# Row-strip spreads and whole-quad add and relu in the edge stage of a graph and mixture-of-experts kernel

## Chip, cores and metric

One core of one Trainium2 chip. The metric is the device time of one execution in microseconds. A profiled execution also leaves a trace; its span is the time from the first to the last traced instruction.

## What is computed

The reference normalises 6250 node rows of 256 features, runs a message-passing layer over 206,250 edges beside a linear-attention layer, adds both to the rows, and then runs a mixture of eight experts. The change lies in the message passing. For each edge (rows[e], cols[e]) and each of two directions:

```python
def _coo_sum(rows, cols, msg_in, msg_out):
    msg_vect = jax.nn.relu(msg_in[rows] + msg_out[cols])
    return jnp.zeros_like(msg_out).at[rows].add(msg_vect)
```

The edges come sorted by target node. The two directions are computed together as 512 columns (two times 256).

## The kernel before, in words

The kernel runs stages one behind the other: `project` (normalise, four projections, tables in DRAM, index columns), `edges` (the message passing, and the attention's key-value products as a side job), `general` (a fallback that does not run here), `nodes`, `route`, `experts`, `finish`. The change touches a little of `project` and the core of `edges`.

**How the edges are tiled.** The edges form 1616 tiles of 128. Four streams (NS = 4) of 404 tiles run side by side; a *quad* is one tile of each of the four streams, so there are 404 quads. Four quads (WQ = 4, numbered c = 0 to 3) make a *window step* i; there are 101 of them. In one window step each stream works on one window of 32 target nodes (W = 32).

**What one quad costs, by engine.**
- GpSimd (POOL, line 791): four indirect DMAs, each gathering 128 rows of the gather table (2304 bytes) into `gb[:, c, s, :]`. It waits first until the quad that used this buffer four quads earlier has been summed (`s_sum`, line 787).
- TensorE (PE), `spread` (lines 1085 to 1096): brings the target's projection to each edge, as a matmul of a 0/1 matrix `hotT` with the window's rows `win`. Those rows are kept as three bf16 parts whose sum is the fp32 value, stacked as 96 rows (32 nodes by 3 parts), so that one matmul with 96 contraction rows adds the parts: four matmuls of 512 columns a quad, one for each stream, into the four banks of `p_bc`. They go in two halves of two, each waiting until the addition of the same half of the quad before has read `p_bc` (line 1092).
- VectorE (DVE), `add` (lines 860 to 867): `gb += p_bc`, in two instructions of 1024 columns, each waiting for its half of the spread. The gather is waited for in line 862.
- ScalarE (ACT), `relu` (lines 1022 to 1027): two instructions of 1024 columns, each behind its half of the addition.
- PE, `sums` (lines 1098 to 1118): four fp32 matmuls (each seen as two in the trace) with 32 output rows each, into four strips of 32 partitions of `p_win`. They wait for both relus of the quad. Behind the fourth quad comes the *carry* (line 1114), a matmul of the last window's result.
- DVE, `mirrored` (lines 869 to 877): a check on duplicate edges, and in single quads one-hot matrices (`onehot` line 842, `spreader` line 851, which makes `hotT` from `rows`, a copy of the relative target numbers in 96 partitions), index copies and `carry`'s shift matrix (line 857).

**The order on each engine** is written out by hand in the `step` functions (lines 782, 958, 1069, 1159) and holds for all windows. On PE a step issues `spread` of the quad, then `sums` of the quad *before*, then the side job's matmul. On DVE: the side job's piece, `add`, the quad's own extra, `mirrored`. On ACT: `relu`, in quad 1 the copy of the last window out of PSUM (`evict`, line 1037), then the side job's piece.

**The side job.** In the first 50 window steps (`gather_kv`, the *first half* below) it computes one tile of keys and values: in quad 0 PE multiplies (line 1128, behind the sums of quad 3 of the window before); ahead of the add of quad 1 DVE reduces and centres (lines 911 to 913), then ACT squares (line 1050, behind the relu of quad 1 and `evict`), ahead of the add of quad 2 DVE reduces the squares (line 916); ACT takes a root (line 1053, behind the relu of quad 2), and DVE scales (lines 920 to 928) ahead of the add of quad 3. In the other 51 window steps (`use_kv`, the *second half*) it is one PE product in quad 0 (line 1156) and two DVE instructions ahead of the add of quad 1 (lines 953 and 955); the last of the 51 has none.

**Loads.** SP loads a window's rows (line 722, four transfers), `rows` (line 728, one broadcast transfer of 96 partitions by 4 KB), clears (line 733) and stores (line 744).

In `project`, ACT stores the relative target numbers to DRAM in the order quad, stream, edge, in 16 pieces (lines 364 to 370), and DVE makes a column with the partition number divided by three (lines 460 to 462).

The halves, as the kernel writes them on ACT:

```python
for r in range(2):
    u = slice(2 * r, 2 * r + 2)
    act.wait_ge(s_add, 2 * q + r + 1)
    S.activation(gb[:, c, u, 0:2 * D], gb[:, c, u, 0:2 * D], ACT.Relu).then_inc(s_relu, 1)
```

Of the kernel before, what the change touches and what calls it, by code (L numbers as in the profile page):

```python
# [14 lines left out]
D = 256  # L15
# [6 lines left out]
NS = 4  # L22
# [25 lines left out]
def graph_moe_kernel(nc, a, out):  # L48

    ctx = ExitStack()  # L50
    with ctx:
# [18 lines left out]
        tabs.rel = dram("relrows", [NQ, NS, 128], BF16)  # L70
# [13 lines left out]
        with ExitStack() as scope:  # L84
            ix = Index()
            ix.src = sb(scope, "src_c", [128, NT], I16)
            ix.dst = sb(scope, "dst_c", [128, NT], I16)
            ix.rel = sb(scope, "rel_c", [128, NT], BF16)
            ix.base_i = sb(scope, "base_i", [128, NW], I32)
            ix.base = sb(scope, "base_f", [128, NW])  # L90
            ix.ones = sb(scope, "ones_sq", [128, 128])
            ix.iota = sb(scope, "iota32", [128, W])
            ix.third = sb(scope, "third", [128, 1])
            ix.diff = sb(scope, "diff", [128, 128])
            ix.delta = sb(scope, "delta", [128, NWS])
            ix.bnd = sb(scope, "bnd", [128, 128])
            ix.sidx = sb(scope, "sidx", [128, NSC], I32)
            ix.bad = sb(scope, "bad", [1, 1], I32)

            project(nc, a, sem, sb, ps, tabs, ident, upper, pcol_i, pcol, x_sb, keep, ix)  # L100
            edges(nc, a, sem, sb, ps, tabs, msum, buf, ident, x_sb, keep, ix)
            general(nc, sem, sb, ps, tabs, msum, ident, upper, pcol, ix)
# [35 lines left out]
def project(nc, a, sem, sb, ps, tabs, ident, upper, pcol_i, pcol, x_sb, keep, ix):  # L138
# [7 lines left out]
    with ExitStack() as st:  # L146
# [143 lines left out]
        def _(pool):  # L290
# [33 lines left out]
            for t in range(TT):  # L324
                if t == FREE:
                    pool.wait_ge(s_rowd, 16 * 19)
                    pool.wait_ge(s_recd, 16 * 3)
# [12 lines left out]
        def _(act):  # L340
# [23 lines left out]
            rq = tabs.rel.rearrange("q s e -> s q e")  # L364
            for s in range(NS):
                lo, hi = s * NQ, (s + 1) * NQ
                for g in range(lo // 128, (hi - 1) // 128 + 1):
                    u, v = max(lo, g * 128), min(hi, g * 128 + 128)
                    act.dma_start(rq[s, u - lo:v - lo, :], relrow[u - g * 128:v - g * 128, g, :]
                                  ).then_inc(s_rowd, 16)  # L370
# [36 lines left out]
        def _(dve):  # L407
# [52 lines left out]
            link(V.tensor_single_scalar(col_i[:, 0:1], pcol_i[:, :], 171, ALU.mult))  # L460
            link(V.tensor_single_scalar(col_i[:, 0:1], col_i[:, 0:1], 9, ALU.logical_shift_right))
            link(V.tensor_copy(ix.third[:, :], col_i[:, 0:1]))
            link(V.tensor_single_scalar(col_i[:, 1:2], pcol_i[:, :], W - 1, ALU.bitwise_and))
            link(V.tensor_copy(junk[:, :], col_i[:, 1:2]))
# [120 lines left out]
def edges(nc, a, sem, sb, ps, tabs, msum, buf, ident, x_sb, keep, ix):  # L585
# [8 lines left out]
    with ExitStack() as st:  # L594
# [42 lines left out]
        hotT = sb(st, "hotT", [3 * W, 2, WQ * NS * 128], BF16)  # L637
        rows = sb(st, "rows", [3 * W, WQ * NS * 128], BF16)
        win = sb(st, "win", [3 * W, 2, NS, 2 * D], BF16)
# [72 lines left out]
        def _(sp):  # L712
# [3 lines left out]
            def load(i, b):  # L716
# [4 lines left out]
                for s in range(NS):  # L721
                    sp.dma_start(win[:, b, s, :],
                                 tabs.window[bass.ds(firsts[s], W), :, :].rearrange("r k d -> (r k) d")
                                 ).then_inc(s_win[b], 16)
                if past(i, 1):
                    sp.wait_ge(s_hotT, i)
                    sp.sem_inc(s_turn)
                sp.dma_start(rows[:, :], tabs.rel[bass.ds(WQ * i, WQ), :, :].rearrange("q s e -> (q s e)")
                             .unsqueeze(0).to_broadcast([3 * W, WQ * NS * 128])).then_inc(s_rows, 16)
# [97 lines left out]
        def _(dve):  # L827
# [19 lines left out]
            def spreader(i, b):  # L847
                dve.wait_ge(s_rows, 16 * i + 16)
                if past(i, 2):
                    dve.wait_ge(s_exp, 8 * i - 8)  # L850
                V.tensor_scalar(hotT[:, b, :], rows[:, :], ix.third[0:3 * W, :], None, ALU.is_equal
# [8 lines left out]
            def add(i, j, c):  # L860
                q = WQ * i + c
                dve.wait_ge(s_g[c], 64 * i + 64)
                for r in range(2):
                    u = slice(2 * r, 2 * r + 2)
                    dve.wait_ge(s_exp, 2 * q + r + 1)
                    V.tensor_tensor(gb[:, c, u, 0:2 * D], gb[:, c, u, 0:2 * D], p_bc[:, u, :], ALU.add  # L866
                                    ).then_inc(s_add, 1)
# [150 lines left out]
        def _(act):  # L1018
# [3 lines left out]
            def relu(i, c):  # L1022
                q = WQ * i + c
                for r in range(2):
                    u = slice(2 * r, 2 * r + 2)
                    act.wait_ge(s_add, 2 * q + r + 1)
                    S.activation(gb[:, c, u, 0:2 * D], gb[:, c, u, 0:2 * D], ACT.Relu).then_inc(s_relu, 1)  # L1027
# [54 lines left out]
        def _(pe):  # L1082
            T = nc.tensor

            def spread(i, j, b, c):
                q = WQ * i + c
                for r in range(2):
                    if c == 0 and r == 0:
                        pe.wait_ge(s_hotT, i + 1)
                        pe.wait_ge(s_win[b], 64 * j + 64)  # L1090
                    if c or past(i, 1):
                        pe.wait_ge(s_add, 2 * q - 1 + r)
                    for u in (2 * r, 2 * r + 1):
                        at = (c * NS + u) * 128
                        last = T.matmul(p_bc[:, u, :], hotT[:, b, at:at + 128], win[:, b, u, :], start=True, stop=True)  # L1095
                    last.then_inc(s_exp, 1)

            def sums(i, j, b, c):
                q = WQ * i + c
                pe.wait_ge(s_relu, 2 * q + 2)  # L1100
# [848 lines left out]
```

## Time and profile before

| | |
|---|---|
| median of 3 runs | 3319.58 us (3317.58 to 3324.6) |
| the profiled execution's own time | 3321.48 us |
| its span | 3319.8 us |
| busy: PE matmul, DVE, ACT, POOL | 72%, 67%, 40%, 56% of the span |
| edge stage: gathers (line 791) issued | from 273.7 to 2446.9 us |
| mean granted TensorE clock | 0.788 of 2.4 GHz |

A busy share is an average over stages with different limits. The edge stage is nearly two thirds of the span, so what counts is what sets the length of a window step there. A row of the view by lines gives, after the tiles, shapes and count, the busy time and the mean of one instruction in ns, then the idle time of the engine just before these instructions and what ended it. A row of the timeline gives start, duration, engine, line and operation, how many instructions were merged into it, and in brackets the idle time before it with what ended that.

### The profile page before, as it was taken

The numbers are of one execution on the slowest core, as the hardware profiler recorded it, in microseconds if no ns is written. First come the engines' busy times: TensorE is split into PE (matmuls) and PEld (weight loads), VectorE is DVE, ScalarE is ACT, GpSimd is POOL, SyncE is SP. The second block draws the span as 40 slices with busy tenths as digits, with TensorE's granted clock in tenths as the row PEclk, the third lists the DMA queues.
The fourth block names the chain that finished last, engine by engine and source line by source line (L and its number), as shares of the span: only waits on it lengthen the run. The fifth ranks groups of instructions, "written<-read, shape, count | busy, mean of one in ns | idle before, by whom it ended". The sixth has DMA issues, their size and how long they took to land. (4 is left out here: it accounts for less than half of the span.)

```text
span 3319.8 us, 43565 instructions
## 1 busy us (share of the span) xinstructions
PE 2404.4 (72%) x8792; PEld 890.3 (27%) x8792; DVE 2225.2 (67%) x4418; ACT 1311.8 (40%) x1843; POOL 1847.8 (56%) x1949
## 2 busy tenths in 40 slices
PE   2994777777777877766676766666759808999980
PEld 1441111111111211111111111111117705576650
DVE  4895889998998888868888888666746631010108
ACT  1652444444444444434444444444425501212115
POOL 2624666666666676767777777777744360000006
PEclk7996677667667676787888888878769958999995
DMA  6657888888888898879999999999952241212105
GB/s 168 207 177 218 263 258 262 270 254 265 264 265 255 263 272 252 274 241 294 291 290 292 289 290 291 292 292 291 290 168 78 63 120 58 81 65 92 52 31 149
DMA packets 308207, 712.69 MB, mean 215 GB/s; under 512 B 76729, under 2 KB 151667, under 8 KB 305722
## 3 DMA queue, kind: packets, MB, share of 16 engines
q0 software_dynamic: 145120, 502.25, 48.0%
q1 hardware_dynamic: 143498, 203.56, 21.4%
q10 hardware_dynamic: 19526, 6.16, 0.8%
q8 instruction: 25, 0.41, 0.0%
q14 instruction: 38, 0.30, 0.0%
HBM read 617.52 MB, written 94.14 MB: 214 GB/s over the span
## 5 line engine op out<-in xcount | busy, mean ns | idle before, releaser
L791 POOL DMA_INDIRECT gb<-gtab,gidx x1616 | 1553.1, 961 | 641.3 <-issue 486.3
L1027 ACT ACTIVATE gb<-gb 128x1024 f32<-128x1024 f32 x808 | 854.0, 1057 | 1213.2 <-DVE gb L866 1183.2
L866 DVE TENSOR_TENSOR gb<-gb,p_bc 128x1024 f32<-128x1024 f32 x808 | 947.9, 1214 | 227.1 <-DMA gb<-gtab,gidx 218.5
L1095 PE MATMUL p_bc<-win,hotT 96*128 96x512 bf16 x1616 | 624.8, 490 | 461.6 <-DVE gb L866 421.1
L1107 PE MATMUL p_win<-gb,edge_hot 128*32 128x512 f32 x3232 | 596.2, 820 | 86.4 <-ACT gb L1027 78.4
L1095 PEld LDWEIGHTS p_bc<-win,hotT 96*128 96x128 bf16 x1616 | 115.5, 104 | 1077.2 <-DVE gb L866 980.0
L875 DVE SCALAR_TENSOR_TENSOR equal<-gb,p_op 128x512 bf16<-128x512 int16 x404 | 273.2, 676 | 0.0
L1734 POOL DMA_DIRECT2D ybuf<-y x8 | 4.4, 546 | 474.0 <-DVE y L1778 474.0
L1748 ACT ACTIVATE hT<-p_hid,b1c 128x512 f32<-128x512 f32 x128 | 88.0, 687 | 448.4 <-PE p_hid L1807 448.4
L1819 PE MATMUL p_y<-w,hT 128*128 128x256 f32 x1024 | 222.4, 379 | 0.8 <-ACT hT L1748 0.8
L1807 PE MATMUL p_hid<-tokT,w 128*128 128x512 f32 x512 | 221.1, 592 | 0.9 <-DVE tokT L1770 0.9
L1819 PEld LDWEIGHTS p_y<-w,hT 128*128 128x128 f32 x1024 | 193.9, 190 | 27.6 <-ACT hT L1748 1.6
L571 PE MATMUL p_col<-w,xT 128*125 128x512 f32 x400 | 182.3, 599 | 0.0
L1778 DVE TENSOR_TENSOR y<-p_y,b 128x256 f32<-128x256 f32 x64 | 27.2, 425 | 220.5 <-PE p_y L1819 220.5
L895 DVE SCALAR_TENSOR_TENSOR same<-p_op,key_f 128x404 bf16<-128x404 f32 x256 | 147.4, 576 | 34.5 <-DVE same L895 34.5
L1107 PEld LDWEIGHTS p_win<-gb,edge_hot 128*32 128x32 f32 x3232 | 72.2, 123 | 356.5 <-ACT gb L1027 340.5
L1114 PE MATMUL p_win<-wres,shift 128*128 128x512 f32 x200 | 147.6, 827 | 0.0
L1765 DVE COPY b1c<-b1T 128x8 f32<-128x8 f32 (+1 forms) x8 | 1.4, 171 | 195.7 <-ACT hT L1748 195.6
L1807 PEld LDWEIGHTS p_hid<-tokT,w 128*128 128x128 f32 x512 | 97.2, 190 | 120.2 <-issue 119.8
L1128 PE MATMUL p_kv<-wkv,edge_xc 128*125 128x512 f32 x200 | 113.9, 699 | 16.2 <-DMA lnb<-in_L_mix_ln_v_b 16.1
L1512 PE MATMUL p_h<-wo,mT 128*125 128x256 f32 x400 | 102.5, 400 | 2.8 <-ACT mT L1484 2.0
L1419 POOL TENSOR_TENSOR xw<-keep,bh 125x256 f32<-125x256 f32 x50 | 36.4, 728 | 111.0 <-DVE x L1441 93.6
(250 smaller groups left out, 2411.0 us busy)
## 6 DMA issues: line engine op xcount, KB each, us to landing
win<-wtab SPq DMA_DIRECT2D x404, 96.0 KB
rows<-relrows SPq DMA_DIRECT2D x101, 384.0 KB
gb<-gtab,gidx POOLq DMA_INDIRECT x1616, 5.8
msum<-wres SPq DMA_DIRECT2D x388, 64.0 KB
wtab<-ws SPq DMA_DIRECT2D x50, 336.0 KB
w<-in_L_ffn_w SPq DMA_DIRECT2D x16, 1024.0 KB, 9.5
gtab<-gs SPq DMA_DIRECT2D x50, 224.0 KB
nparts<-msum SPq DMA_DIRECT2D x50, 224.0 KB
```

Of the source, the lines that this page charges most:

```text
L571: last = nc.tensor.matmul(pt[0:P, s % 2, :], xT[:, s % 2, k, :], w[:, k, c * D:(c + 2) * D], start=(k == 0), stop=(k == 1))
L791: pool.indirect_dma_start(gb[:, c, s, :], None, tabs.gather, bass.IndirectOffsetOnAxis(gidx[:, b, s, c:c + 1], 0)).then_inc(s_g[c], 16)
L866: V.tensor_tensor(gb[:, c, u, 0:2 * D], gb[:, c, u, 0:2 * D], p_bc[:, u, :], ALU.add).then_inc(s_add, 1)
L875: V.scalar_tensor_tensor(equal[:, :, :], listed[:, c, :, :], 0.0, own_p[:, b, :, c:c + 1].to_broadcast([128, NS, NB]), ALU.add, ALU.is_equ ...
L895: V.scalar_tensor_tensor(same[:, 0:CUT], key_p, 0.0, key[:, bass.ds(off + (h * CUT + 1), CUT)], ALU.add, ALU.is_equal, accum_out=sacc[:, b ...
L1027: S.activation(gb[:, c, u, 0:2 * D], gb[:, c, u, 0:2 * D], ACT.Relu).then_inc(s_relu, 1)
L1095: last = T.matmul(p_bc[:, u, :], hotT[:, b, at:at + 128], win[:, b, u, :], start=True, stop=True)
L1107: last = T.matmul(p_win[u * W:(u + 1) * W, b, :], hot[:, b, u, c, :], gb[:, c, u, 0:2 * D], start=(c == 0), stop=final)
L1114: last = T.matmul(p_win[:, b, :], shift[:, :], wres[:, 1 - b, :], start=False, stop=not end)
L1128: last = T.matmul(p_kv[0:P, :], xc[:, k, :], wkv[:, k, :], start=(k == 0), stop=(k == 1))
L1807: last = nc.tensor.matmul(p_h[:, g % 4, :], w1[:, b, k, f * 128:(f + 1) * 128], tokT[:, k, half * 512:(half + 1) * 512], start=(k == 0), s ...
L1819: last = nc.tensor.matmul(p_y[:, j % 2, 0:D], hT[:, f, j * 128:(j + 1) * 128], w2[:, b, f, :], start=(f == 0), stop=(f == F - 1))
```

## The change

`hotT`, `rows` and `win` use all 128 partitions as four strips of 32, one for each stream. A stream's window lies in its strip as 32 partitions with the three parts side by side. A spread is now three matmuls a stream with 32 contraction rows each, accumulated in `p_bc`: twelve a quad, ordered by part and then by strip, in place of four with 96 rows. `hotT` shrinks from 96 by 2048 to 128 by 512, and so does `rows`, which comes in four transfers in place of one. The addition and the relu of a quad become one instruction of 2048 columns each; the next spread waits for the whole addition, the sums for the whole relu. The column that `rows` is compared with becomes the partition number modulo 32, and the DRAM table of relative target numbers is stored in plain order in two pieces in place of 16.

```diff
-        tabs.rel = dram("relrows", [NQ, NS, 128], BF16)
+        tabs.rel = dram("relrows", [NT, 128], BF16)
...
-                    pool.wait_ge(s_rowd, 16 * 19)
+                    pool.wait_ge(s_rowd, 16 * 5)
...
-            rq = tabs.rel.rearrange("q s e -> s q e")
-            for s in range(NS):
-                lo, hi = s * NQ, (s + 1) * NQ
-                for g in range(lo // 128, (hi - 1) // 128 + 1):
-                    u, v = max(lo, g * 128), min(hi, g * 128 + 128)
-                    act.dma_start(rq[s, u - lo:v - lo, :], relrow[u - g * 128:v - g * 128, g, :]
-                                  ).then_inc(s_rowd, 16)
+            act.dma_start(tabs.rel[0:whole, :].rearrange("(g r) e -> r g e", r=128), relrow[:, 0:RG - 1, :]
+                          ).then_inc(s_rowd, 16)
+            act.dma_start(tabs.rel[whole:NT, :], relrow[0:NT - whole, RG - 1, :]).then_inc(s_rowd, 16)
...
-            link(V.tensor_single_scalar(col_i[:, 0:1], pcol_i[:, :], 171, ALU.mult))
-            link(V.tensor_single_scalar(col_i[:, 0:1], col_i[:, 0:1], 9, ALU.logical_shift_right))
-            link(V.tensor_copy(ix.third[:, :], col_i[:, 0:1]))
             link(V.tensor_single_scalar(col_i[:, 1:2], pcol_i[:, :], W - 1, ALU.bitwise_and))
+            link(V.tensor_copy(ix.strip[:, :], col_i[:, 1:2]))
...
-        hotT = sb(st, "hotT", [3 * W, 2, WQ * NS * 128], BF16)
-        rows = sb(st, "rows", [3 * W, WQ * NS * 128], BF16)
-        win = sb(st, "win", [3 * W, 2, NS, 2 * D], BF16)
+        hotT = sb(st, "hotT", [128, 2, WQ * 128], BF16)
+        rows = sb(st, "rows", [128, WQ * 128], BF16)
+        win = sb(st, "win", [128, 2, 3, 2 * D], BF16)
...
-                    sp.dma_start(win[:, b, s, :],
-                                 tabs.window[bass.ds(firsts[s], W), :, :].rearrange("r k d -> (r k) d")
+                    sp.dma_start(win[s * W:(s + 1) * W, b, :, :], tabs.window[bass.ds(firsts[s], W), :, :]
                                  ).then_inc(s_win[b], 16)
...
-                sp.dma_start(rows[:, :], tabs.rel[bass.ds(WQ * i, WQ), :, :].rearrange("q s e -> (q s e)")
-                             .unsqueeze(0).to_broadcast([3 * W, WQ * NS * 128])).then_inc(s_rows, 16)
+                for s in range(NS):
+                    sp.dma_start(rows[s * W:(s + 1) * W, :],
+                                 tabs.rel[bass.ds(WQ * i + s * NQ, WQ), :].rearrange("q e -> (q e)").unsqueeze(0)
+                                 .to_broadcast([W, WQ * 128])).then_inc(s_rows, 16)
...
-                dve.wait_ge(s_rows, 16 * i + 16)
+                dve.wait_ge(s_rows, 64 * i + 64)
                 if past(i, 2):
                     dve.wait_ge(s_exp, 8 * i - 8)
-                V.tensor_scalar(hotT[:, b, :], rows[:, :], ix.third[0:3 * W, :], None, ALU.is_equal
+                V.tensor_scalar(hotT[:, b, :], rows[:, :], ix.strip[:, :], None, ALU.is_equal
                                 ).then_inc(s_hotT, 1)
...
                 dve.wait_ge(s_g[c], 64 * i + 64)
-                for r in range(2):
-                    u = slice(2 * r, 2 * r + 2)
-                    dve.wait_ge(s_exp, 2 * q + r + 1)
-                    V.tensor_tensor(gb[:, c, u, 0:2 * D], gb[:, c, u, 0:2 * D], p_bc[:, u, :], ALU.add
-                                    ).then_inc(s_add, 1)
+                dve.wait_ge(s_exp, 2 * q + 2)
+                V.tensor_tensor(gb[:, c, :, 0:2 * D], gb[:, c, :, 0:2 * D], p_bc[:, :, :], ALU.add).then_inc(s_add, 1)
...
-                for r in range(2):
-                    u = slice(2 * r, 2 * r + 2)
-                    act.wait_ge(s_add, 2 * q + r + 1)
-                    S.activation(gb[:, c, u, 0:2 * D], gb[:, c, u, 0:2 * D], ACT.Relu).then_inc(s_relu, 1)
+                act.wait_ge(s_add, q + 1)
+                S.activation(gb[:, c, :, 0:2 * D], gb[:, c, :, 0:2 * D], ACT.Relu).then_inc(s_relu, 1)
...
-                for r in range(2):
-                    if c == 0 and r == 0:
-                        pe.wait_ge(s_hotT, i + 1)
-                        pe.wait_ge(s_win[b], 64 * j + 64)
-                    if c or past(i, 1):
-                        pe.wait_ge(s_add, 2 * q - 1 + r)
-                    for u in (2 * r, 2 * r + 1):
-                        at = (c * NS + u) * 128
-                        last = T.matmul(p_bc[:, u, :], hotT[:, b, at:at + 128], win[:, b, u, :], start=True, stop=True)
-                    last.then_inc(s_exp, 1)
+                if c == 0:
+                    pe.wait_ge(s_hotT, i + 1)
+                    pe.wait_ge(s_win[b], 64 * j + 64)
+                if c or past(i, 1):
+                    pe.wait_ge(s_add, q)
+                for k in range(3):
+                    for u in range(NS):
+                        strip = slice(u * W, (u + 1) * W)
+                        last = T.matmul(p_bc[:, u, :], hotT[strip, b, c * 128:(c + 1) * 128], win[strip, b, k, :],
+                                        start=(k == 0), stop=(k == 2))
+                        if k == 2 and u % 2:
+                            last.then_inc(s_exp, 1)
...
-                pe.wait_ge(s_relu, 2 * q + 2)
+                pe.wait_ge(s_relu, q + 1)
```

## Rows read from the trace of the kernel before

**Rows 1.** Busy by stretch (PE, PEld, DVE, ACT, POOL; PEclk, DMA share, GB/s)

```profile
800.00:1000.00 200.00, 155.72 (x520) 37.65 (x520) 180.61 (x342) 88.78 (x108) 136.52 (x144) 0.69 0.88 262
...
1200.00:1400.00 200.00, 154.62 (x523) 37.63 (x524) 162.09 (x272) 89.61 (x109) 140.53 (x146) 0.70 0.87 266
...
1800.00:2000.00 200.00, 137.62 (x534) 28.21 (x530) 159.56 (x307) 90.58 (x98) 151.84 (x159) 0.82 0.93 290
```

**Rows 2.** View by lines and forms, first half, 330 to 1380 us

```profile
L791 POOL DMA_INDIRECT gb<-gtab,gidx x755 | 727.3, 963 | 323.6 <-issue 239.6 <-PE p_win L1107 84.0
L866 DVE TENSOR_TENSOR gb<-gb,p_bc 128x1024 f32<-128x1024 f32 x378 | 443.2, 1213 | 7.0 <-DVE hs L916 2.5
L1027 ACT ACTIVATE gb<-gb 128x1024 f32<-128x1024 f32 x378 | 399.5, 1057 | 584.5 <-DVE gb L866 570.5
...
L913 DVE TENSOR_TENSOR cen<-p_kv,hs 125x512 f32<-125x512 f32 x47 | 32.5, 691 | 1.8 <-DVE hs L912 0.2
L911 DVE TENSOR_REDUCE hs<-p_kv 125x8 f32<-125x512 f32 x47 | 32.4, 690 | 51.6 <-PE p_kv L1128 51.6
L916 DVE TENSOR_REDUCE hs<-sq 125x8 f32<-125x512 f32 x47 | 32.2, 686 | 43.8 <-ACT sq L1050 43.8
L1050 ACT ACTIVATE sq<-cen 125x512 f32<-125x512 f32 x48 | 30.3, 631 | 0.0
```

**Rows 3.** Timeline of one window step of the first half, add of quad 1 to the next

```profile
1198.93 2.34 DVE L866 TENSOR_TENSOR gb<-gb,p_bc 128x1024 f32<-128x1024 f32 x2
...
1203.40 0.69 DVE L916 TENSOR_REDUCE hs<-sq 125x8 f32<-125x512 f32 x1 [0.92 <-ACT sq L1050]
...
1204.23 2.35 DVE L866 TENSOR_TENSOR gb<-gb,p_bc 128x1024 f32<-128x1024 f32 x2
...
1207.58 0.28 ACT L1053 ACTIVATE hs<-hs,eps 125x8 f32<-125x8 f32 x1
...
1207.97 0.20 DVE L920 RECIPROCAL hs<-hs 125x8 f32<-125x8 f32 x1
1208.09 1.86 SPq L722 DMA_DIRECT2D win<-wtab  x4
...
1210.26 2.34 DVE L866 TENSOR_TENSOR gb<-gb,p_bc 128x1024 f32<-128x1024 f32 x2
...
1211.51 2.19 ACT L1027 ACTIVATE gb<-gb 128x1024 f32<-128x1024 f32 x2 [3.65 <-DVE gb L866]
...
1213.75 1.93 PE L1107 MATMUL p_win<-gb,edge_hot 128*32 128x512 f32 x8
...
1215.61 2.08 PE L1114 MATMUL p_win<-wres,shift 128*128 128x512 f32 x2
...
1219.61 1.03 PE L1095 MATMUL p_bc<-win,hotT 96*128 96x512 bf16 x4
...
1219.81 0.69 DVE L911 TENSOR_REDUCE hs<-p_kv 125x8 f32<-125x512 f32 x1 [3.24 <-PE p_kv L1128]
...
1221.35 1.21 DVE L866 TENSOR_TENSOR gb<-gb,p_bc 128x1024 f32<-128x1024 f32 x1
```

**Rows 4.** View by lines and forms, second half, 1600 to 2300 us

```profile
L791 POOL DMA_INDIRECT gb<-gtab,gidx x556 | 530.7, 955 | 169.4 <-issue 160.3 <-PE p_win L1107 9.1
L866 DVE TENSOR_TENSOR gb<-gb,p_bc 128x1024 f32<-128x1024 f32 x278 | 326.4, 1214 | 146.6 <-DMA gb<-gtab,gidx 145.7
...
L851 DVE TENSOR_SCALAR hotT<-rows,third 96x2048 bf16<-96x2048 bf16 x35 | 27.9, 797 | 0.0
```

**Rows 5.** Timeline of PE, second half: sums of quad 3 and the product behind the carry

```profile
1806.43 1.07 PE L1107 MATMUL p_win<-gb,edge_hot 128*32 128x512 f32 x8 [0.48 <-ACT gb L1027]
...
1808.39 1.88 PE L1156 MATMUL p_kv<-wkv,edge_xc 128*125 128x512 f32 x4
```

**Rows 6.** View of line 791: count, duration in ns (min/median/max), first and last start

```profile
L791 POOL DMA_INDIRECT gb<-gtab,gidx x1616: 940/947/2361, 273.7 to 2446.9; - x180
```

**Rows 7.** Timeline of ACT in the project stage, first root behind the stores

```profile
66.68 0.29 ACT L378 ACTIVATE rstd<-mv,eps 125x1 f32<-125x1 f32 x1 [5.35 <-DVE mv L508]
```

More of the change, by code:

```diff
@@ L92, in graph_moe_kernel @@
             ix.iota = sb(scope, "iota32", [128, W])
-            ix.third = sb(scope, "third", [128, 1])
+            ix.strip = sb(scope, "strip", [128, 1])
             ix.diff = sb(scope, "diff", [128, 128])
```

## The prediction

> **What bounds the kernel now.** I read the busy times by stretch first, to see that the edge stage has two halves. The first half issues 144 to 146 gathers in 200 us, the second 159, at a granted clock of 0.69 to 0.70 against 0.82 [rows 1]. Sixteen gathers make a window step, so a step takes about 22.1 us in the first half and 20.1 in the second (200 x 16 / 159).
>
> Then the view by lines says who is late. In the second half POOL never stops: 556 gathers of 955 ns with 0.30 us ahead of each fill the 700 us, and only 9.1 us of the idle time is a wait for sums; DVE waits 145.7 us for gathers [rows 4]. That half runs at POOL's pace, and the compute chain has 145.7 us of slack over 34.75 steps, 4.2 us a step.
>
> In the first half it is the reverse. The adds have 7.0 us of idle time ahead of them in 1050, POOL waits 84.0 us for sums, and DVE waits at two places of the side job: 51.6 us at line 911 for PE's product, 43.8 us at line 916 for ACT's squares [rows 2]. The timeline shows the loop that closes there [rows 3], in three legs from add to add:
> - Quad 1 to quad 2, 5.30 us (1198.93 to 1204.23): add, relu, then on ACT the eviction and the squares, then line 916, which waited 0.92 us.
> - Quad 2 to quad 3, 6.03 us (to 1210.26): add, relu, ACT's root (ending at 1207.86), line 920 at 1207.97, the scalings.
> - Quad 3 to the next quad 1, 11.09 us (to 1221.35): add, relu (ending at 1213.70), then on PE sums, carry and product, line 911 at 1219.81 after 3.24 us of waiting, the centring.
>
> Together 22.42 us, close to the stretch's mean of 22.2 (1050 us, 378 / 8 steps, rows 2). Each leg starts with add and relu and goes on with a piece of the side job that is queued behind the relu or fed by it. Whatever lets a relu end later makes a leg longer; that is what I look for in the change.
>
> **Part by part.**
>
> *Add and relu as one instruction each.* An add of 1024 columns takes 1213 ns, of 512 columns 691 [rows 2], so 512 columns cost 0.52 us and 2048 columns take 1.21 + 2 x 0.52 = 2.26 us; the pair took 2.34 [rows 3]. DVE gains 0.08 us a quad. A relu of 1024 columns takes 1057 ns, an ACT instruction of 512 columns 631 [rows 2]: 0.426 us per 512 columns, so 2048 take 1.91 us; the pair took 2.19. ACT gains 0.28 us of work a quad. But the halves were a pipeline: the first relu began 1.25 us behind the add's start, the second ended at 3.44 us (1210.26 to 1213.70, [rows 3]). Now the relu begins at 2.26 + 0.03 and ends at 4.20 us: **0.76 us later in each quad.** Bounds: with no fixed part at all, 4 x 0.52 and 4 x 0.426 us, it ends 0.38 us later; with the pairs' full times, 2.34 + 2.19, it ends 1.12 later. I take the middle value, as it comes from the slopes of the same instructions.
>
> *The three legs of the first half.* Quad 1 to 2: eviction, squares and line 916 follow the relu directly: +0.76, to 6.06. Quad 2 to 3: the root ended 0.18 us behind the relu, so now 4.38 us behind the add's start, and line 920 goes at 4.42 where it went at 3.74: +0.68, to 6.71. (DVE itself, which was busy until line 920, will wait there; hotT's shorter line 851 helps nobody.) Quad 3 to 1: +0.76, to 11.85. Sum **+2.20 us a step, over 50 steps +110 us**. POOL then waits longer for sums, at no further cost, since its own 20.1 us lie under 24.4.
>
> *The twelve row-strip matmuls.* No row of before shows strips of contraction rows, so I bound them. Four matmuls at the upper clock level took 1.03 us [rows 3]; taking 512 columns at 2.4 GHz, 0.215 us each, 0.17 is left as lead. If four strips run at once, a quad has three rounds: 0.17 + 3 x 0.215 = 0.82 us, 1.46 at the lower level. If all twelve follow one another: 2.75 or 5.33. The nearest row is the sums: eight matmuls in four strips of output columns took 1.07 us [rows 5], and 1.93 at the lower level, while two full-width matmuls of the same 512 columns took 2.08 there [rows 3]. So strips of columns overlap about fourfold, and I take the same for strips of rows. Then the spread costs nothing, even at 1.46 us: behind quad 3 it is done at 2.3 + 1.46 = 3.76 us, ahead of the sums at 4.25; behind the product it lies beside the centring (1.58 us from the product's end to the add); in the other legs it is done 2 us ahead of the next add. Its wait for the whole addition holds up the sums behind it on PE too, and that as well ends at 3.76. If the sums were not late by the relu, this cover would be gone and 0.3 us a step would show.
>
> The Trainium skill (TensorE: Matmul & The Clock Gate, section "Measured speedup vs the span model") gives 3.07 for four row strips of 512 columns; no run here shows it yet. By it, as an estimate, a spread takes 12 x 0.215 / 3.07 + 0.17 = 1.0 us, and the sum stays as it is.
>
> *Second half.* With sums, carry and product at the lower level (6.06 us from 1213.75 to line 911, [rows 3]) and a spread of 1.46 behind them, quad 3 to 1 takes 4.25 + 6.06 + 1.46 = 11.8 and each other leg 2.3 + 1.46 = 3.8: 19.4 us, still under POOL's 20.1. At the upper level (3.84 us, 1806.43 to 1810.27, [rows 5]) it is less. So nothing is lost. POOL may gain: its gathers average 955 ns here [rows 4] against a median of 947 [rows 6], and some of the longer ones may come from line 851, which falls to a quarter of its columns. Bounds 0 and 16 x 8 ns x 51 steps = -6.5 us; taken as **-4 us**.
>
> *Loads.* `rows` falls from 384 to 128 KB a step, in four transfers: SP issues three more at 1.86 / 4 = 0.47 us [rows 3], 1.4 us a step, ahead of the clears and the store; they are needed a step later. Gathers may land sooner, but no add of the first half waits for them and POOL sets the second: nothing. The first `rows` lands sooner, with more issues ahead of the side job's weights: 0, between -6 and +3 us.
>
> *Project.* ACT drops 14 DMA issues, about 6.6 us by SP's price, and then stood 5.35 us idle until DVE's statistics were there [rows 7]; POOL waits for fewer stores, late in the stage. Nothing. DVE loses one tiny instruction, under 0.3 us. If the statistics came earlier, ACT's issues would be next.
>
> **Sum.** 3321.5 (the profiled execution's own time, span 3319.8 and 1.7 around it) + 110 - 4 = 3427.5; the median of the runs shown is 1.9 us lower, so 3426. With the relu's bounds in all legs, 0.38 x 3 x 50 = 57 and 1.12 x 3 x 50 = 168, this case alone reaches from 3370 to 3490.
>
> **Rivals.**
> 1. *DVE's own work sets the first half.* It is busy 0.90 of it [rows 1]. Then the change shortens a step by 4 x 0.08 for the adds and about 0.55 for line 851 (0.797 us now, [rows 4], for a quarter of the columns and the same fixed part): 0.87 x 50 = -44, time **3272**. It decides where DVE is never idle between quad 3 and quad 1. Against: from 1200 to 1400 DVE is busy 0.81 and the step is no shorter [rows 1].
> 2. *The clock stays up in the first half.* Sums to line 911 then take 3.88 in place of 6.06: the third leg is 4.25 + 3.88 + 1.54 = 9.7, the step 9.7 + 6.06 + 6.71 = 22.5 against 22.2, +15 - 4: **3330**; with the relu nearer its lower bound it comes under 3313. For: the second half has 0.82. Against: PE's gap ahead of the spread of quad 3 grows by the relu's delay.
> 3. *Strips overlap two by two*: 2.75 us a spread at the lower level; behind quad 3 the sums start at 2.3 + 2.75 = 5.05 in place of 4.25: +40, **3466**. For: twelve weight loads of 128 columns must pass. Against: the column strips.
> 4. *Strips in series.* At the upper level also 2.75; first half 5.05 + 3.88 + 2.75 = 11.7, the step as forecast; second half 11.7 + 2 x 5.05 = 21.8 against 20.1, 51 x 1.7 = +87: **3513**. At the lower level (5.33) both halves would take over 33 us a step, but PE would hardly idle any more.
>
> **How the numbers follow.** Forecast 0.63; DVE's work 0.09; clock 0.12 (0.03 faster, 0.05 no change, 0.04 slower); two by two 0.08; series 0.08. About 0.2% (6.6 us) is what a measurement of this kernel can tell from no change. So faster 0.12, same 0.05, slower 0.83. The range from 3316 to 3500 leaves out the series and the faster cases, 0.20 together.
>
> **What would show it.** Right: line 866 with 2048 columns at about 2.26 us and the relu at 1.91, ending 4.2 us behind the add's start; line 916 waiting about 1.7 us a step, a new wait of about 1 us ahead of line 920, 24.4 us a step in the first half with POOL waiting over 4 us for sums; 20.0 in the second with POOL unbroken; spreads at 0.8 to 1.0 us at the upper level. Wrong: a first half under 22.2 us (rival 1, or 2 with the clock above 0.8), spreads of 1.4 us and more at the upper level (3, 4), or adds of the second half that wait for PE.

## The result and the profile after

The changed kernel takes 3421.88 us (median of 4 runs, 3420.12 to 3423.98) against 3318.58 for the kernel before (4 runs, 3316.77 to 3324.6): a ratio of **1.0308** [1.0290, 1.0326], slower by about 103 us. Its profiled execution took 3420.12 us with a span of 3418.5.

The view by lines and forms of the first half (330 to 1480 us), the counterpart of [rows 2]. In the numbering after the change L786 is the gather, L859 the add, L1017 the relu, L1085 the spread, L903 the reduction of the product, L908 the reduction of the squares, L912 the reciprocal:

```profile
L786 POOL DMA_INDIRECT gb<-gtab,gidx x748 | 709.2, 948 | 440.8 <-issue 206.4 <-PE p_win L1099 206.0 <-DVE equal L867 28.4
L859 DVE TENSOR_TENSOR gb<-gb,p_bc 128x2048 f32<-128x2048 f32 x187 | 426.6, 2281 | 14.0 <-PE p_bc L1085 7.0 <-DVE hs L908 1.9
L1017 ACT ACTIVATE gb<-gb 128x2048 f32<-128x2048 f32 x187 | 357.2, 1910 | 720.4 <-DVE gb L859 717.3 <-issue 3.1
...
L903 DVE TENSOR_REDUCE hs<-p_kv 125x8 f32<-125x512 f32 x47 | 32.5, 692 | 86.1 <-PE p_kv L1120 86.0
L908 DVE TENSOR_REDUCE hs<-sq 125x8 f32<-125x512 f32 x47 | 32.2, 686 | 83.9 <-ACT sq L1040 83.9
...
L846 DVE TENSOR_SCALAR hotT<-rows,strip 128x512 bf16<-128x512 bf16 x47 | 16.9, 359 | 0.0
...
L912 DVE RECIPROCAL hs<-hs 125x8 f32<-125x8 f32 x47 | 9.5, 203 | 51.3 <-ACT hs L1043 51.3
```

The work on DVE and ACT did shrink: per quad the add is 2.28 us where the pair took 2.34, the relu 1.91 where it took 2.19 [rows 3]. But DVE stands idle longer at three places: 1.83 us a step for the product (1.10 before, 51.6 / 47 in [rows 2]), 1.79 for the squares (0.93 before) and 1.09 for the root, where no wait stood before, as the same view of the kernel before shows (330 to 1380 us):

```profile
L920 DVE RECIPROCAL hs<-hs 125x8 f32<-125x8 f32 x47 | 9.1, 194 | 0.0
```

POOL waits 206.0 us for sums, 4.4 us a step, where it waited 1.8.

The busy times by stretch (columns as in [rows 1]):

```profile
800.00:1000.00 200.00, 133.91 (x736) 34.39 (x740) 159.05 (x278) 75.11 (x66) 122.42 (x130) 0.64 0.78 227
1200.00:1400.00 200.00, 133.13 (x737) 34.01 (x740) 143.45 (x215) 75.21 (x66) 124.11 (x132) 0.64 0.79 229
1800.00:2000.00 200.00, 140.08 (x860) 31.77 (x860) 157.06 (x272) 84.05 (x60) 151.39 (x160) 0.75 0.91 279
```

The first half issues 130 to 132 gathers in 200 us instead of 144 to 146; every engine there is *less* busy than before. The second half issues 160 instead of 159. All of the loss is in the first half. One of its steps in the timeline, the counterpart of [rows 3]:

```profile
1210.65 2.27 DVE L859 TENSOR_TENSOR gb<-gb,p_bc 128x2048 f32<-128x2048 f32 x1
...
1212.96 1.91 ACT L1017 ACTIVATE gb<-gb 128x2048 f32<-128x2048 f32 x1 [6.09 <-DVE gb L859]
...
1215.24 0.63 ACT L1040 ACTIVATE sq<-cen 125x512 f32<-125x512 f32 x1
...
1215.91 0.69 DVE L908 TENSOR_REDUCE hs<-sq 125x8 f32<-125x512 f32 x1 [1.77 <-ACT sq L1040]
1216.74 2.29 DVE L859 TENSOR_TENSOR gb<-gb,p_bc 128x2048 f32<-128x2048 f32 x1
...
1219.07 1.91 ACT L1017 ACTIVATE gb<-gb 128x2048 f32<-128x2048 f32 x1 [3.19 <-DVE gb L859]
...
1219.09 1.47 PE L1085 MATMUL p_bc<-win,hotT 32*128 32x512 bf16 x12 [2.23 <-DVE gb L859]
...
1220.88 0.28 ACT L1043 ACTIVATE hs<-hs,eps 125x8 f32<-125x8 f32 x1
...
1221.20 0.20 DVE L912 RECIPROCAL hs<-hs 125x8 f32<-125x8 f32 x1 [1.10 <-ACT hs L1043]
...
1223.56 2.28 DVE L859 TENSOR_TENSOR gb<-gb,p_bc 128x2048 f32<-128x2048 f32 x1
...
1225.87 1.91 ACT L1017 ACTIVATE gb<-gb 128x2048 f32<-128x2048 f32 x1 [4.71 <-DVE gb L859]
...
1227.84 1.94 PE L1099 MATMUL p_win<-gb,edge_hot 128*32 128x512 f32 x8 [0.47 <-ACT gb L1017]
...
1229.70 2.01 PE L1106 MATMUL p_win<-wres,shift 128*128 128x512 f32 x2
...
1231.55 1.88 PE L1120 MATMUL p_kv<-wkv,edge_xc 128*125 128x512 f32 x4
...
1233.36 0.83 PE L1085 MATMUL p_bc<-win,hotT 32*128 32x512 bf16 x12
...
1233.46 0.69 DVE L903 TENSOR_REDUCE hs<-p_kv 125x8 f32<-125x512 f32 x1 [3.13 <-PE p_kv L1120]
...
1235.00 2.28 DVE L859 TENSOR_TENSOR gb<-gb,p_bc 128x2048 f32<-128x2048 f32 x1
```

Read it by the chain: the add starts at 1210.65, the relu begins only when all 2048 columns are added and ends at 1214.87, 4.22 us behind the add's start; the squares are queued behind it on ACT, and DVE waits 1.77 us for them. The same happens with the root in the next leg, and with the sums on PE in the third. A spread of twelve strip matmuls takes 0.83 us at the upper clock level (1233.36) and 1.47 at the lower (1219.09).

The starts of all adds of the first half, taken from the timeline of DVE, give the mean length of each leg over 49 steps, for this kernel and for those of the experiments (us):

| kernel | quad 1 to 2 | quad 2 to 3 | quad 3 to 1 | step |
|---|---|---|---|---|
| before | 5.30 | 6.06 | 10.91 | 22.27 |
| after | 6.09 | 6.79 | 11.68 | 24.56 |
| e1_halves | 5.30 | 5.97 | 10.79 | 22.06 |
| e2_merged | 6.09 | 6.79 | 11.02 | 23.90 |
| e3_relu_halves | 6.18 | 6.85 | 11.97 | 25.00 |
| e4_act_order | 4.22 | 5.57 | 11.73 | 21.52 |
| e5_strip_order | 6.09 | 6.79 | 11.67 | 24.55 |
| e6_before_act | 4.29 | 6.05 | 10.62 | 20.97 |
| e7_halves_act | 4.29 | 5.63 | 10.51 | 20.42 |
| e8_act_pe | 4.24 | 5.56 | 12.94 | 22.74 |

**The balance of the two profiled executions.** From the first add of quad 1 to the last one of the first half: 1203.32 us against 1091.03 before, +112.3. The start of the edge stage: the first add of quad 1 begins at 301.56 against 307.59, -6.0. From there to the last add: 1047.16 against 1053.17, -6.0. The remainder is -1.6. Together they make the 98.7 by which the spans differ.

The second half, 1700 to 2400 us, the counterpart of [rows 4]:

```profile
L786 POOL DMA_INDIRECT gb<-gtab,gidx x559 | 530.2, 948 | 170.4 <-issue 156.7 <-PE p_win L1099 10.1 <-DVE equal L867 3.7
L859 DVE TENSOR_TENSOR gb<-gb,p_bc 128x2048 f32<-128x2048 f32 x140 | 320.1, 2286 | 112.2 <-DMA gb<-gtab,gidx 108.7 <-PE p_bc L1085 2.4
```

POOL is still unbroken, with gathers of 948 ns instead of 955. The compute chain has less slack, 108.7 us of waiting for gathers instead of 145.7, and that costs nothing as long as it is there.

### The profile page after: what moved, and what is told of

It is laid out like the page before. It is cut to its first block and busy times, and to the rows that moved or that the text cites. A ratio compares the mean times of both kernels' runs of the same rounds, so it can differ in the third digit from the quotient of the medians.

```text
span 3418.5 us, 48968 instructions
## 1 busy us (share of the span) xinstructions
PE 2345.3 (69%) x12024; PEld 903.7 (26%) x12024; DVE 2172.4 (64%) x4012; ACT 1229.7 (36%) x1439; POOL 1828.7 (53%) x1949
## 5 line engine op out<-in xcount | busy, mean ns | idle before, releaser
L786 POOL DMA_INDIRECT gb<-gtab,gidx x1616 | 1534.1, 949 | 761.0 <-issue 450.6
L1017 ACT ACTIVATE gb<-gb 128x2048 f32<-128x2048 f32 x404 | 771.7, 1910 | 1398.1 <-DVE gb L859 1395.0
L859 DVE TENSOR_TENSOR gb<-gb,p_bc 128x2048 f32<-128x2048 f32 x404 | 922.7, 2284 | 186.9 <-DMA gb<-gtab,gidx 166.4
L1099 PE MATMUL p_win<-gb,edge_hot 128*32 128x512 f32 x3232 | 643.2, 881 | 227.0 <-ACT gb L1017 225.5
L1085 PE MATMUL p_bc<-win,hotT 32*128 32x512 bf16 x4848 | 447.2, 484 | 487.1 <-DVE gb L859 457.6
L1085 PEld LDWEIGHTS p_bc<-win,hotT 32*128 32x128 bf16 x4848 | 102.0, 104 | 967.1 <-DVE gb L859 776.8
L1106 PE MATMUL p_win<-wres,shift 128*128 128x512 f32 x200 | 186.9, 1035 | 0.0
L1120 PE MATMUL p_kv<-wkv,edge_xc 128*125 128x512 f32 x200 | 113.3, 695 | 12.8 <-DMA lnb<-in_L_mix_ln_v_b 12.8
L1148 PE MATMUL p_kv<-wkv,edge_xc 128*125 128x512 f32 x200 | 112.2, 689 | 0.0
```

The source lines that it names most:

```text
L786: pool.indirect_dma_start(gb[:, c, s, :], None, tabs.gather, bass.IndirectOffsetOnAxis(gidx[:, b, s, c:c + 1], 0)).then_inc(s_g[c], 16)
L859: V.tensor_tensor(gb[:, c, :, 0:2 * D], gb[:, c, :, 0:2 * D], p_bc[:, :, :], ALU.add).then_inc(s_add, 1)
L1017: S.activation(gb[:, c, :, 0:2 * D], gb[:, c, :, 0:2 * D], ACT.Relu).then_inc(s_relu, 1)
L1085: last = T.matmul(p_bc[:, u, :], hotT[strip, b, c * 128:(c + 1) * 128], win[strip, b, k, :], start=(k == 0), stop=(k == 2))
L1099: last = T.matmul(p_win[u * W:(u + 1) * W, b, :], hot[:, b, u, c, :], gb[:, c, u, 0:2 * D], start=(c == 0), stop=final)
L1106: last = T.matmul(p_win[:, b, :], shift[:, :], wres[:, 1 - b, :], start=False, stop=not end)
```

## The experiments

### e1_halves: strips kept, halves back

From the kernel after, addition and relu go back to halves. The spread still waits for both.

```diff
-                dve.wait_ge(s_exp, 2 * q + 2)
-                V.tensor_tensor(gb[:, c, :, 0:2 * D], gb[:, c, :, 0:2 * D], p_bc[:, :, :], ALU.add).then_inc(s_add, 1)
+                for r in range(2):
+                    u = slice(2 * r, 2 * r + 2)
+                    dve.wait_ge(s_exp, 2 * q + r + 1)
+                    V.tensor_tensor(gb[:, c, u, 0:2 * D], gb[:, c, u, 0:2 * D], p_bc[:, u, :], ALU.add
+                                    ).then_inc(s_add, 1)
...
-                    pe.wait_ge(s_add, q)
+                    pe.wait_ge(s_add, 2 * q)
...
-                pe.wait_ge(s_relu, q + 1)
+                pe.wait_ge(s_relu, 2 * q + 2)
```

(The relu goes back in the same way, each half waiting for its own addition as in the kernel before.)

> Row strips, small rows and one-shot loads as in the changed kernel, but addition and relu of a quad in two halves again; the next spread waits for both halves. Theory (the merged instructions end the relu 0.77 us later in each of three legs of a first-half step): relu ends 3.44 us behind the add's start again, legs 1 and 2 back to 5.30 and 6.06 us, leg 3 near 11.2 (the spread of quad 0 now ends at 2.36 + 1.46 = 3.8 us, behind the relu's 3.44, so up to 0.35 us of it show), 50 x 2 us gone: 3318 to 3325. Rival (the strips or a lower clock cost the time): 3400 and more.

Measured: 3294.58 us, ratio 0.9935 [0.9916, 0.9954]; the kernel before took 3318.31 beside it. Legs 1 and 2 are back at 5.30 and 5.97: their loss comes with the merging and not with the strips. With the halves in place the strips and the smaller loads are a *gain* of 24 us, which the theory did not have. By the traces (28 us between the profiled executions) nearly all of it lies in three parts: 6.6 us at the start, about 10 in the first half (49 x 0.21) and about 9 in the second, where gathers average 946 ns. So merging add and relu on top of the strips costs 127 us (3421.88 less 3294.58), more than the net result.

### e2_merged: halves merged, no strips

From the kernel before, with addition and relu in one instruction each and the waits of the change, with four 96-row matmuls.

```diff
-                for r in range(2):
-                    u = slice(2 * r, 2 * r + 2)
-                    act.wait_ge(s_add, 2 * q + r + 1)
-                    S.activation(gb[:, c, u, 0:2 * D], gb[:, c, u, 0:2 * D], ACT.Relu).then_inc(s_relu, 1)
+                act.wait_ge(s_add, q + 1)
+                S.activation(gb[:, c, :, 0:2 * D], gb[:, c, :, 0:2 * D], ACT.Relu).then_inc(s_relu, 1)
```

(The addition in the same way; the spread waits for `q` additions, the sums for `q + 1` relus.)

> The kernel before (96-row spreads, 384 KB of rows a step) with addition and relu of a quad as one instruction each. Theory: legs longer by 0.79, 0.74 and 0.77 us as in the changed kernel, first half 24.5 us a step, second half and start as before: 3319 + 112 = 3431 (3420 to 3440), some 10 us slower than the changed kernel. Rival (strips or clock): 3319.

Measured: 3399.3 us, ratio 1.0246 [1.0229, 1.0263]. The merge alone costs 81 us (the kernel before took 3318.31 beside it), and the strips on top of it another 23 to the 3421.88 of the kernel after, where the theory had them 10 us faster. Legs 1 and 2 are 6.09 and 6.79, as in the kernel after to 0.01 us: the merge alone makes them. The third leg is 11.02, only 0.11 longer than before, and that is why the time lies 32 us under the expected one. PE's part of that leg in its timeline:

```profile
1204.22 1.89 PE L1090 MATMUL p_bc<-win,hotT 96*128 96x512 bf16 x4 [0.97 <-DVE gb L864]
...
1206.16 1.94 PE L1102 MATMUL p_win<-gb,edge_hot 128*32 128x512 f32 x8
...
1208.03 1.43 PE L1109 MATMUL p_win<-wres,shift 128*128 128x512 f32 x2
...
1209.29 1.88 PE L1123 MATMUL p_kv<-wkv,edge_xc 128*125 128x512 f32 x4
...
1211.21 0.69 DVE L908 TENSOR_REDUCE hs<-p_kv 125x8 f32<-125x512 f32 x1 [2.17 <-PE p_kv L1123]
```

From the start of the sums to the reduction 5.05 us, where the kernel after takes 5.62 (1227.84 to 1233.46): the granted clock rises in the middle of the carry here and at its end there. Over the first half a carry matmul averages 832 ns in this kernel and 1066 in the kernel after, 1002 before. The sums begin 4.28 us behind the add of quad 3 in both merged kernels, and began 3.49 behind it before. So the delay of the relu was there in leg 3 too, and an earlier rise of the clock gave most of it back.

### e3_relu_halves: only the relu in halves

From the kernel after, the relu in two halves behind the one addition.

```diff
-                act.wait_ge(s_add, q + 1)
-                S.activation(gb[:, c, :, 0:2 * D], gb[:, c, :, 0:2 * D], ACT.Relu).then_inc(s_relu, 1)
+                for r in range(2):
+                    u = slice(2 * r, 2 * r + 2)
+                    act.wait_ge(s_add, q + 1)
+                    S.activation(gb[:, c, u, 0:2 * D], gb[:, c, u, 0:2 * D], ACT.Relu).then_inc(s_relu, 1)
```

> The changed kernel with only the relu in two halves, both behind the whole addition. Theory (only the end of the relu counts): the relu pair takes 2.19 in place of 1.91 us and ends 4.50 us behind the add's start, 0.28 later in three legs of 50 steps: 3422 + 42 = 3464 (3455 to 3472). Rival (fewer or larger instructions matter, not the relu's end): 3422 or between it and the time before.

Measured: 3438.49 us, ratio 1.0365 [1.0348, 1.0382], 16.6 us over the kernel after. The direction is right, the size two fifths of what was expected: with their data ready the two halves take 1048 ns each, so the relu ends about 0.1 later per quad and not 0.28. Legs 1 and 2 grow by 0.09 and 0.05. Leg 3 grows by 0.29, of which only 0.09 is the relu's end; the other 0.20 lie on PE's way from the sums to the reduction, 6.05 us for 5.85 in the mean. A pair gains nothing by itself. What the kernel before gained was the *overlap* of the first relu with the second addition.

### e4_act_order and e6_before_act: the side job ahead of the relu

If the loss comes from what is queued behind the relu, then moving the side job's squares and root ahead of the relu on ACT must take it away. Both their inputs are there by then. The same edit in the kernel after (e4) and in the kernel before (e6):

```diff
-                if piece and c == 0:
+                if piece:
                     piece(i, c)
                 relu(i, c)
                 if c == 1 and past(i, 1):
                     evict(i - 1, 1 - b, j - 1 + b)
-                if piece and c:
-                    piece(i, c)
```

> The changed kernel with one edit on ScalarE: the side job's squares (quad 1) and root (quad 2) go ahead of the quad's relu in place of behind it. Theory: legs 1 and 2 then no longer contain the relu; leg 1 becomes DVE's own work, about 4.3 us in place of 6.09, leg 2 about 5.7 in place of 6.79, leg 3 stays 11.7: 21.7 us a step, 3422 - 142 = 3280 (3265 to 3300). Rival (the loss lies in PE, the strips or the clock): within 15 us of 3422.

> The kernel before with ScalarE's squares and root ahead of the quad's relu. Theory: leg 1 falls to DVE's own work, about 4.3 us in place of 5.30; leg 2 stays near 6.0, as there DVE itself was busy until line 920 (line 851 with 2048 columns); leg 3 stays 10.9: 21.2 us a step, 3318 - 54 = 3264 (3255 to 3280). Rival (these waits were not on the path): 3318.

Measured: e4 3268.72 us, ratio 0.9848 [0.9827, 0.9868]; e6 3260.79 us, ratio 0.9819 [0.9803, 0.9836]. Both times lie in the expected ranges. In e6 leg 1 falls to 4.29 and leg 2 stays at 6.05, as said; leg 3 is 0.29 shorter than before, which the theory did not have, and the second half 6.0 us longer. In e4 legs 1 and 2 fall to 4.22 and 5.57 although the relu is still whole. The view by lines of its first half (330 to 1380 us) shows the two waits gone and the third still there:

```profile
L903 DVE TENSOR_REDUCE hs<-p_kv 125x8 f32<-125x512 f32 x48 | 33.2, 692 | 95.0 <-PE p_kv L1118 95.0
L908 DVE TENSOR_REDUCE hs<-sq 125x8 f32<-125x512 f32 x48 | 32.7, 681 | 0.0
...
L912 DVE RECIPROCAL hs<-hs 125x8 f32<-125x8 f32 x48 | 9.5, 199 | 0.0
```

So the wait behind the relu on ACT is the cause of the loss in two of the three legs. The edit takes 153 us off the changed kernel, more than the change had cost, and with it the two kernels lie 8 us apart in place of 103. (The strips' gain is in that too; e7 takes the two apart.)

### e5_strip_order: twelve matmuls by strip instead of by part

```diff
-                for k in range(3):
-                    for u in range(NS):
+                for u in range(NS):
+                    for k in range(3):
                         strip = slice(u * W, (u + 1) * W)
```

> The changed kernel with the twelve matmuls of a spread ordered by strip and then by part, so that three in a row use the same strip. Theory (strips overlap only where neighbours in the queue lie in different strips): 9 or 10 rounds of 512 columns in place of 3: 2.1 to 2.3 us at the upper level in place of 0.82, 4.0 to 4.4 at the lower in place of 1.46; leg 3 longer by about 2 us, the other legs by 0 to 0.5: 3500 or more, up to 3900 where the second half no longer keeps POOL's pace. Rival (order does not matter, all four strips run on their own): 0.8 and 1.5 us and 3422.

Measured: 3419.52 us, ratio 1.0306 [1.0289, 1.0323], the same as the kernel after. Its spreads, at the upper and at the lower level:

```profile
1210.71 0.85 PE L1085 MATMUL p_bc<-win,hotT 32*128 32x512 bf16 x12 [2.14 <-DVE gb L859]
...
1216.81 1.49 PE L1085 MATMUL p_bc<-win,hotT 32*128 32x512 bf16 x12 [2.23 <-DVE gb L859]
```

0.02 us more than in the kernel after, not a series. The theory's picture, in which strips overlap only where neighbouring instructions lie in different strips, fell; the rival was right. The records of the single matmuls show how. In the spread at 1210.71 four matmuls start within 34 ns, the next four 0.23 to 0.26 us behind the first, the last four 0.44 to 0.48. By the program the matmul that first signals `s_exp` (the third of strip 1) is the sixth of the twelve; in all 404 spreads its record is the tenth in order of start. So matmuls queued behind it for other strips started ahead of it: what waits for the matmul before it in its own strip does not hold the other strips.

### e7_halves_act: strips, halves and the new order

e1_halves and the edit of e4 together.

> Row strips with addition and relu in halves and ScalarE's squares and root ahead of the relu. Theory: legs 4.3, 5.6 and 10.8 us, 20.7 a step, only just above POOL's 20.1: 3294 - 67 = 3227 (3215 to 3245). Rival (POOL or the gathers already bind): 3270 and more.

Measured: 3215.87 us, ratio **0.9689** [0.9673, 0.9705]: faster than both kernels and within the expected range. Its first half, 330 to 1380 us:

```profile
L786 POOL DMA_INDIRECT gb<-gtab,gidx x811 | 788.8, 973 | 261.5 <-issue 230.1 <-PE p_win L1102 30.4 <-DVE equal L870 0.9
...
L906 DVE TENSOR_REDUCE hs<-p_kv 125x8 f32<-125x512 f32 x48 | 33.0, 688 | 39.6 <-PE p_kv L1123 39.6
L911 DVE TENSOR_REDUCE hs<-sq 125x8 f32<-125x512 f32 x48 | 32.7, 681 | 0.0
```

A step takes 20.42 us, near POOL's own pace. Beside e4 it shows what the merge costs once ACT's order is mended: legs 1 and 2 differ by less than 0.07 us, leg 3 by 1.22, the medians by 52.9 us. What is left of the loss is in leg 3: the sums behind the relu, and PE's way from there (in numbers further down).

### e8_act_pe: the product ahead of the sums

From e4, the side job's product in quad 0 goes ahead of the sums of quad 3 on PE, to take leg 3 off the relu as well.

```diff
                 spread(i, j, b, c)
+                if piece and c == 0:
+                    piece(i, c)
                 if c:
                     sums(i, j, b, c - 1)
                 elif past(i, 1):
                     sums(i - 1, j - 1 + b, 1 - b, WQ - 1)
-                if piece:
+                if piece and c:
                     piece(i, c)
```

> The changed kernel (merged addition and relu) with ScalarE's order as before this and, on PE, the side job's product of quad 0 ahead of the sums of the quad before. Theory: leg 3 no longer contains sums and carry: about 8.5 us in place of 11.7; legs 4.2, 5.6 and 8.5 make 18.3, so POOL's 20.1 us bind in the first half too: 3269 - 1.4 x 50 = 3200 (3190 to 3230), and the merged instructions then cost nothing. Rival (the later sums hold back POOL's buffers): 3250 and more.

Measured: 3332.34 us, ratio 1.0043 [1.0026, 1.0060]: a miss by over 130 us. The timeline shows a step in which DVE has four pair checks (line 887, further comparisons of edge keys):

```profile
806.14 0.57 DVE L887 SCALAR_TENSOR_TENSOR same<-p_op,key_f 128x404 bf16<-128x404 f32 x1
...
809.04 0.42 DVE L926 TENSOR_TENSOR kacc<-kacc,p_kv 128x256 f32<-128x256 f32 x1
...
809.60 3.75 PE L1118 MATMUL p_kv<-wkv,edge_xc 128*125 128x512 f32 x4 [3.26 <-DVE kacc L926]
...
813.28 1.94 PE L1097 MATMUL p_win<-gb,edge_hot 128*32 128x512 f32 x8
...
817.29 2.29 DVE L859 TENSOR_TENSOR gb<-gb,p_bc 128x2048 f32<-128x2048 f32 x1 [2.27 <-PE p_bc L1083]
```

The product writes the PSUM tile that DVE reads in line 926, and that line comes behind the pair checks. PE waits 3.26 us for it with the sums, the carry and the next spread queued behind, and the product itself then takes 3.75 us where it took 1.88 in the step shown of the kernel after, so the add of quad 1 waits as well. From 330 to 1380 us PE waits so in 32 of 46 steps. The wait was in the kernel before too, hidden behind the sums. Leg 3 runs from 8.45 us at best to 14.43. Where no pair checks stand (1200 to 1400 us) the kernel issues 154 gathers in 200 us, with them (800 to 1000) 136. The idea is right for some steps and moves the wait in the others. The time is in the rival's range, but not by the rival's way: POOL does wait longer for sums, 144.8 us from 330 to 1380 us where e4 has 74.0, but the adds wait only 3.3 us for gathers there and 93.8 for the spread.

## Why the prediction came out as it did

The forecast was 3426 us, and 3421.88 were measured. In legs 1 and 2 the mechanism is the one that was forecast. Leg 3 has the right length, but not only for the reason given, and three smaller terms were off.

**The delay of the relu** (2.26 + 0.03 + 1.91, ending 4.20 us behind the add's start): the trace shows 4.22. That merging makes it, not the strips, is shown by e1 and e2 from both sides; that in legs 1 and 2 it costs time through what is queued behind it on ACT, by e4 and e6.

**The three legs** (+0.76, +0.68, +0.76): measured +0.79, +0.74, +0.77, together 2.29 us for 2.20. Leg 2 fitted least: the root ends 4.42 us behind the add's start, not 4.38, and the scalings behind the reciprocal take 2.36 us in the step shown where 2.29 stood in [rows 3]. Over 49 steps the legs make +112.3, where the text had +110 for 50.

The third leg came out so close in part by luck. Split into its three pieces, as means over the 49 steps (us):

| kernel | add of quad 3 to the sums | sums to the reduction | reduction to the add of quad 1 |
|---|---|---|---|
| before | 3.49 | 5.86 | 1.56 |
| after | 4.28 | 5.85 | 1.55 |
| e1_halves | 3.77 | 5.43 | 1.60 |
| e2_merged | 4.28 | 5.11 | 1.64 |
| e4_act_order | 4.28 | 5.81 | 1.65 |
| e7_halves_act | 3.59 | 5.37 | 1.54 |

The first piece carries the relu's delay, +0.79, as predicted. The second, PE's way through sums, carry and product, the prediction took as fixed. Between these two kernels it was; in the others of the table it moves by up to 0.75 us, as the clock rises earlier or later on it. So the same merge costs leg 3 +0.11 without strips (e2 beside before), +0.89 on top of the strips (after beside e1) and +1.22 with ACT's order mended (e4 beside e7). In e1 the whole spread also holds the sums back, to 3.8 us behind the add in most steps, as the prediction had it for such a case; in e7 it does so in about a third of the steps. The relu's delay is therefore worth 0.51 of the 0.89 and 0.69 of the 1.22, and PE's way 0.42 and 0.44; the third piece makes up the rest.

**The strips** (0.82 us, 1.46 at the lower level, no cost): 0.83 and 1.47 in the timeline. Four strips of rows do overlap fourfold: without the lead of 0.17 the twelve matmuls take 0.65 us, three rounds of 0.22. By the 3.07 of the Trainium skill (TensorE: Matmul & The Clock Gate, section "Measured speedup vs the span model") the estimate was 1.0 us; the trace shows 0.83 and decides. Taken over the whole 0.83 us the factor is 12 x 0.215 / 0.83 = 3.1, so the estimate was too long by the lead that it added. The step "costs nothing" holds in neither pair that shows it: with halves, strips and loads together give 24 us (e1 beside before), with merged instructions they cost 23 (after beside e2), as PE's way in leg 3 then takes 5.85 us for 5.11. Of the 103 us, then, 81 come with the merge alone and the rest only when strips and merge meet.

**The terms that were mis-sized.** The start of the edge stage was put at 0 and measured -6.0, at the lower bound. The first product waits for the last of the side job's weights, which SP issues behind `rows`:

```profile
296.38 3.60 PE L1120 MATMUL p_kv<-wkv,edge_xc 128*125 128x512 f32 x4 [12.75 <-DMA lnb<-in_L_mix_ln_v_b]
```

It began at 302.23 before. In e2, with the old loads, it began at 298.79, of which 2.2 us are an earlier start of the stage; in e1, with the new ones, at 295.95, of which 0.9 are. So most of the gain goes with the loads: a third of the bytes of `rows` is ahead of the weights. (e2 leaves `project` as it was, so its 2.2 us are a difference between runs.) The prediction had weighed the three more issues of SP against that, and the bytes were worth more. The second half was put at -4 and came out at -6.0; 16 x 7 ns x 51 steps is 5.7, gathers of 948 ns for 955. The gain comes with strips and loads: from the last add of quad 1 in the first half to the last add of all, it is 1043.9 to 1047.9 us in the seven kernels that have them and 1053.2 to 1059.2 us in the three that don't. That the smaller line 851 is the reason, as the prediction thought possible, is not shown. Against the 3427.5 of the sum the profiled execution lies 7.4 us lower: +2.3 by the legs, -6.0 by the start, -2.0 by the second half and the -1.6 that is left make -7.3. (The relu's bounds, added up, give 3373 to 3484 and not 3370 to 3490.)

**What was to be seen.** The reciprocal's new wait of about 1 us (1.09), the squares' wait of about 1.7 (1.79), 24.4 us a step (24.56), POOL's wait of over 4 us (4.4) and 20.0 us in the second half (200 x 16 / 160) are in the trace.

**The rivals.** DVE's own work (3272) fell: DVE is busy 0.72 to 0.80 of the stretches in the first half, less than before. The clock staying up (3330) fell: it was granted at 0.64 there where it had been 0.69 to 0.70. Strips two by two (3466) and in series (3513) fell by the spreads of 0.83 us.

**Where the expectations missed.** e1 lacked the 24 us of the strips and loads; e2 the clock in leg 3; e3 took 0.28 for a pair that costs 0.1; e6 had the time, but not the shorter leg 3 and the longer second half; e5's picture of the overlap was wrong; e8 overlooked the wait for line 926.

## What to carry to other kernels

Two instructions in place of one can be a pipeline between engines. Before merging them, look at when the *last* consumer of the data ends and at what is queued behind it: here 0.34 us of saved work a quad made the relu end 0.79 later, and 2.3 us a step were lost. Where an engine serves a main chain and a side job, put the side job's piece ahead of the main chain's instruction if its input is there earlier; that was worth 59 us in the kernel before and 153 in the merged one. Before moving work on an in-order engine, list every wait it has, also those that are hidden today.

## What the runs showed of the hardware that was not expected

Twelve accumulating matmuls in four row strips took nearly the same time by strip as by part (0.85 and 0.83 us), as matmuls of one strip started ahead of ones queued earlier for another. Two relus of 1024 columns with their data ready took 1048 ns each, not 1057. The second half's granted clock fell from 0.82 to 0.75, and the half took no longer: POOL's gathers set its pace. And the clock's rise behind the gap of quad 3 falls into the sums, the carry or the product depending on the kernel, which moves PE's way in leg 3 between 5.11 us (e2) and 6.05 (e3) a step: a carry matmul averages 832 ns in e2, 906 in e1, 1002 before and 1066 after. No run isolates what decides it. In e2 PE goes from the spread (1.89 us) to the sums without a gap, where it stands idle for 0.47 us in the kernel after; but the step of [rows 3] has no gap ahead of the sums either, and there the whole carry is at the lower level (2.08 us). It stays open, and so does the split of e1's 24 us between strips and loads in the two halves.
